# A graph network's scatter and gather loops on GpSimd written out, and its slab bounds taken from the histogram

**Trace summary.** How to read it: one execution, slowest core, us unless ns; L and a number is a source line. 1 busy time by engine, 2 the same in 40 slices (tenths; PEclk the granted TensorE clock), 3 DMA queues, 4 the chain that set the end, 5 groups by cost and what they waited for, 6 DMA issues and landing times. The chain is left out here.

```text
span 6424.2 us, 34309 instructions
## 1 busy us (share of the span) xinstructions
PE 2158.6 (34%) x10027; PEld 1129.0 (18%) x10027; DVE 1892.9 (29%) x3466; ACT 373.7 (6%) x584; POOL 3173.5 (49%) x3397
## 2 busy tenths in 40 slices
PE   0112542210122132599999999830000000000000
PEld 0111531100011011244444444410000000000000
DVE  9988973000000000011111111442222222222222
ACT  0100001000000000011111111310000000000000
POOL 0006777777777777300000000037777777777776
PEclk9555556555566566799999999975555555555555
DMA  9200000110211122477767777333333333333333
GB/s 429 124 26 17 0 0 20 40 40 0 64 57 40 40 80 80 112 239 221 235 219 243 232 226 234 132 128 102 95 102 96 101 101 96 102 95 102 95 102 88
DMA packets 544674, 731.70 MB, mean 114 GB/s; under 512 B 112421, under 2 KB 495014, under 8 KB 529270
## 3 DMA queue, kind: packets, MB, share of 16 engines
q1 hardware_dynamic: 440630, 540.43, 25.3%
q0 software_dynamic: 101984, 106.70, 7.1%
q10 hardware_dynamic: 2016, 84.02, 3.0%
HBM read 513.74 MB, written 217.20 MB: 114 GB/s over the span
## 5 line engine op out<-in xcount | busy, mean ns | idle before, releaser
L125 POOL DMA_INDIRECT scratch_counts<-cell_slots x1568 | 1552.4, 990 | 553.8 <-issue 473.4
L1344 POOL DMA_INDIRECT gathered<-scratch_table,table_index_slots x1568 | 1508.7, 962 | 549.8 <-issue 472.9
L920 PE MATMUL banks<-counts_window,m_parts 128*128 128x512 f16 (+1 forms) x6370 | 1351.6, 373 | 1188.6 <-DMA counts_window<-scratch_counts 1174.7
L1386 DVE SCALAR_TENSOR_TENSOR best<-best,cap_slots,gathered 128x128 f32<-128x128 f32 x1568 | 553.2, 353 | 1475.8 <-DMA gathered<-scratch_table,table_index_slots 1423.6
L920 PEld LDWEIGHTS banks<-counts_window,m_parts 128*128 128x128 f16 x6370 | 606.5, 99 | 1930.0 <-DMA counts_window<-scratch_counts 943.6
L1339 POOL COPY table_index_slots<-table_index 128x16 int32 (+1 forms) x98 | 20.2, 206 | 1596.0 <-ACTq L1301 1595.5
L1088 DVE SCALAR_TENSOR_TENSOR difference<-banks,packed,gate_r 128x512 f32<-128x512 f32 (+1 forms) x65 | 46.8, 719 | 2265.1 <-ACT gate_z L1004 2265.1
L1414 PE MATMUL banks<-identity,all_through_spread 128*128 128x128 f32 x1 | 0.5, 474 | 2092.0 <-DVE all_through_spread L1397 2092.0
L1414 PEld LDWEIGHTS banks<-identity,all_through_spread 128*128 128x128 f32 x1 | 0.2, 184 | 2092.2 <-DVE all_through_spread L1397 2092.2
L750 PE MATMUL banks<-one_hot_low,one_hot_high 128*64 128x128 bf16 x1536 | 183.8, 313 | 135.8 <-DVE one_hot_high L695 135.8
L492 POOL IOTA spare_cells<- 128x2048 int32 x1 | 1.8, 1835 | 453.7 <-POOLq L142 453.7
(11 more groups left out here) (232 smaller groups left out, 1888.8 us busy)
## 6 DMA issues: line engine op xcount, KB each, us to landing
counts_window<-scratch_counts SPq DMA_DIRECT2D x60, 3200.0 KB, 11.9
counts_window<-scratch_counts SPq DMA_DIRECT2D x60, 3072.0 KB, 11.5
scratch_maxima<-best SPq DMA_DIRECT2D x98, 1024.0 KB, 4.4
scratch_counts<-zeros ACTq DMA_DIRECT2D x13, 6272.0 KB, 99.6
scratch_counts<-cell_slots POOLq DMA_INDIRECT x1568
scratch_table<-table_rows SPq DMA_DIRECT2D x49, 512.0 KB, 2.6
gathered<-scratch_table,table_index_slots POOLq DMA_INDIRECT x1568
counts_window<-scratch_counts SPq DMA_DIRECT2D x5, 800.0 KB, 5.6
```

Of the source, the lines that this page charges most:

```text
L125: nc.gpsimd.indirect_dma_start(out=dram["counts"], out_offset=bass.IndirectOffsetOnAxis(ap=indices_of(slots[:, slot])[:, j:j + 1], axis=0) ...
L920: last = mm(psum[:, SUMS, :width], parts[t % 2][:, k, i, :], counts[:, k, :width], start=(k == 0 and i == 0), stop=(k == TILES - 1 and i = ...
L1344: nc.gpsimd.indirect_dma_start(out=rows[:, slot, j, :], out_offset=None, in_=dram["table"], in_offset=bass.IndirectOffsetOnAxis(ap=index_s ...
L1386: v.scalar_tensor_tensor(out=best[:, slot, j, :], in0=before, scalar=cap_slots[:, slot, j:j + 1], in1=rows[:, slot, j, :], op0=ALU.min, op ...
```

**Timings so far.**

| what | before |
|---|---|
| time, median of 3 runs | 6422.51 us |
| the profiled execution: its time, its span | 6425.98 us, 6424.2 us |
| GpSimd busy | 3173.5 us (49%) |
| VectorE busy | 1892.9 us (29%) |
| TensorE matmul busy | 2158.6 us (34%) |
| GpSimd's first and last start of the scatter | 518.4, 2653.0 us |
| between the two parts of the scatter, on GpSimd | last start 1005.31, next 1010.39 us |
| GpSimd's gather, first and last start | 4250.55, 6327.64 us |
| VectorE idle before the first work after the edges' description | 85.28 us |
| TensorE idle before the products with the counts, waiting for the counts' DMA | 1174.7 us of 1188.6 |
| VectorE idle before the running maximum, waiting for gathered rows | 1423.6 us of 1475.8 |

**Reference program.**

```python
# 6250 nodes, 128 features, 200000 edges sorted by dst; dst is 6250 * uniform ** 2, so low nodes have most edges
def step(h, w):                                   # 5 times
    m = h @ w
    agg = jax.ops.segment_sum(m[src], dst, num_segments=n_nodes)
    gi, gh = agg @ gru_wih.T + gru_bih, h @ gru_whh.T + gru_bhh
    ...                                           # GRU cell
    return ((1.0 - z) * n + z * h, None)
...
hw = jnp.einsum('ni,rio->rno', h, weight)         # 8 relations
msg = hw[rel, src] + bias[rel]
agg = jax.ops.segment_max(msg, dst, num_segments=n)
```

**Change tried.** GpSimd's two loops are written out: each indirect DMA reads its indices (and, in the scatter, its counts) at their own address, and the copies to slots, the wait for each copy and the helper semaphores are gone. The wait for the slab before the last stays. The 13 compares and sums over all sorted keys, and the load of those keys, are gone. In their place a matrix product of the histogram's sums per 128 nodes with a triangular matrix gives the edges through each 128 nodes, and every fourth of those is taken; the small arithmetic on the result is the same and comes at the end of VectorE's part of the stage.

```diff
@@ scatter_slabs
-    def slab(pair, slot, again):
-        if again:
-            pool.wait_ge(landed[slot], pair * (16 * SLAB) + first // 2 * (16 * SLAB))
-            held.take()
-        nc.gpsimd.tensor_copy(slots[:, slot], mem["cells"][:, bass.ds(pair * 2 + (slot + first), 1), :]
-                              .rearrange("p one w -> p (one w)")).then_inc(copied, 1)
-        pool.wait_ge(copied, pair * 2 + (slot + 1))
-        held.take()
+    indices, counts = indices_of(mem["cells"]), counts_of(mem["cells"])
+    for s in range(first, first + count):
+        slot = s % 2
+        if s >= first + 2:
+            pool.wait_ge(landed[slot], 16 * SLAB * (s // 2))
         for j in range(SLAB):
             nc.gpsimd.indirect_dma_start(
                 out=dram["counts"],
-                out_offset=bass.IndirectOffsetOnAxis(ap=indices_of(slots[:, slot])[:, j:j + 1], axis=0),
-                in_=counts_of(slots[:, slot])[:, j:j + 1], in_offset=None).then_inc(landed[slot], 16)
-    for slot in range(2):
-        slab(0, slot, False)
-    with pool.Fori(1, count // 2) as pair:
-        for slot in range(2):
-            slab(pair, slot, True)
+                out_offset=bass.IndirectOffsetOnAxis(ap=indices[:, s, j:j + 1], axis=0),
+                in_=counts[:, s, j:j + 1], in_offset=None).then_inc(landed[slot], 16)
@@ describe_edges, GpSimd and SyncE
+            nc.gpsimd.affine_select(out=below_or_at[:], in_=below[:], compare_op=ALU.is_ge, fill=0.0, base=0,
+                                    pattern=[[1, HIGH]], channel_multiplier=-1).then_inc(iotas, 1)
+            pool.wait_ge(iotas, 4)
...
-            sp.dma_start(sorted_keys[:].bitcast(I32), dram["keys"][1:1 + SORTED].rearrange("(p c) -> p c", p=P)).then_inc(sorted_in, 16)
@@ describe_edges, VectorE
-            dve.wait_ge(sorted_in, 16)
-            done(v.memset(ones_col[:], 1.0), windows_step)
-            for n in range(WINDOWS):
-                bound = np.array([FLOAT_BIT | ((n + 1) * WIN) << DST_SHIFT], np.int32)
-                settled(windows_step)
-                done(v.tensor_scalar(is_below[:], sorted_keys[:], float(bound.view(np.float32)[0]), None, ALU.is_lt), windows_step)
-                settled(windows_step)
-                done(v.tensor_reduce(window_below[:, n:n + 1], is_below[:], AX, ALU.add), windows_step)
...
+            dve.wait_ge(windows_summed, 1)
+            done(v.tensor_copy(slab_row[:], psum[0:1, BELOW, WIN // P - 1:WINDOWS * (WIN // P):WIN // P]), windows_step)
@@ describe_edges, TensorE
-            pe.wait_ge(windows_step.sem, marks["below"])
-            mm(psum[0:1, BELOW, 0:WINDOWS], ones_col[:], window_below[:], start=True, stop=True).then_inc(windows_summed, 1)
...
+            mm(psum[0:1, BELOW, 0:HIGH], last_col[:], below_or_at[:], start=True, stop=True).then_inc(windows_summed, 1)
@@ running_maximum, GpSimd
-            def gather(pair, slot, again):
-                if again:
-                    pool.wait_ge(slot_read[slot], pair)
-                nc.gpsimd.tensor_copy(index_slots[:, slot, :],
-                                      mem["table_index"][:, bass.ds(pair * (2 * SLAB) + slot * SLAB, SLAB)]).then_inc(copied, 1)
-                pool.wait_ge(copied, pair * 2 + (slot + 1))
-                held.take()
+            for s in range(SLABS):
+                slot = s % 2
+                if s >= 2:
+                    pool.wait_ge(slot_read[slot], s // 2)
                 for j in range(SLAB):
+                    edge = s * SLAB + j
                     nc.gpsimd.indirect_dma_start(
                         out=rows[:, slot, j, :], out_offset=None, in_=dram["table"],
-                        in_offset=bass.IndirectOffsetOnAxis(ap=index_slots[:, slot, j:j + 1], axis=0)).then_inc(gathered[slot], 16)
+                        in_offset=bass.IndirectOffsetOnAxis(ap=mem["table_index"][:, edge:edge + 1], axis=0)).then_inc(gathered[slot], 16)
```

More of the change, by code:

```diff
@@ L109, in scatter_slabs @@
     assert first % 2 == 0 and count % 2 == 0
-    slots = ctx.enter_context(nc.sbuf_tensor(f"cell_slots_{first}", [P, 2, BLOCK_WORDS], I32))
-    copied = ctx.enter_context(nc.semaphore(f"cells_copied_{first}"))
-    held = WaitHolder(nc, ctx, pool, f"slab_turns_{first}")
     landed = mem["landed"]
-    def slab(pair, slot, again):
-        if again:
-            pool.wait_ge(landed[slot], pair * (16 * SLAB) + first // 2 * (16 * SLAB))
-            held.take()
-        nc.gpsimd.tensor_copy(slots[:, slot], mem["cells"][:, bass.ds(pair * 2 + (slot + first), 1), :]
-                              .rearrange("p one w -> p (one w)")).then_inc(copied, 1)
-        pool.wait_ge(copied, pair * 2 + (slot + 1))
-        held.take()
+    indices, counts = indices_of(mem["cells"]), counts_of(mem["cells"])
[3 more added lines that the diff above has]
+            pool.wait_ge(landed[slot], 16 * SLAB * (s // 2))
         for j in range(SLAB):
@@ L573, in describe_edges @@
         below = sb("strictly_below", [HIGH, HIGH], F32)
+        below_or_at = sb("below_or_at", [HIGH, HIGH], F32)
         place_f = sb("last_place", [HIGH, P], F32)
@@ L579, in describe_edges @@
         no_run = sb("no_run_in", [P, 1], F32)
[L581 to L584, removed]
         slab_row = sb("slab_of_last_edge", [1, WINDOWS], I32)
-        keys_in, iotas, sorted_in = sem("keys_again_in"), sem("iotas"), sem("sorted_keys_in")
+        keys_in, iotas = sem("keys_again_in"), sem("iotas")
         windows_step, windows_summed = Count(sem("windows_counted")), sem("windows_summed")
-        marks = {}
         key_step = Count(sem("key_step"))
@@ L627, in settled @@
                 dve.wait_ge(count.sem, count.value)
-            dve.wait_ge(sorted_in, 16)
-            done(v.memset(ones_col[:], 1.0), windows_step)
-            for n in range(WINDOWS):
-                bound = np.array([FLOAT_BIT | ((n + 1) * WIN) << DST_SHIFT], np.int32)
-                settled(windows_step)
-                done(v.tensor_scalar(is_below[:], sorted_keys[:], float(bound.view(np.float32)[0]), None, ALU.is_lt), windows_step)
-                settled(windows_step)
-                done(v.tensor_reduce(window_below[:, n:n + 1], is_below[:], AX, ALU.add), windows_step)
[L638 to L657, removed]
+            dve.wait_ge(iotas, 5)
             done(v.tensor_copy(psum[:, IOTA, 0:P], iota_f[:]))
@@ L732, in _ @@
             ndone(v.tensor_copy(mem["node_place"][:], psum[:, SPARE, 0:TILES]))
+            dve.wait_ge(windows_summed, 1)
+            done(v.tensor_copy(slab_row[:], psum[0:1, BELOW, WIN // P - 1:WINDOWS * (WIN // P):WIN // P]), windows_step)
+            settled(windows_step)
+            done(v.tensor_scalar(slab_row[:], slab_row[:], SLAB_EDGE_BITS, None, ALU.logical_shift_right), windows_step)
+            settled(windows_step)
+            done(v.tensor_scalar(slab_row[:], slab_row[:], 1.0, float(SLABS - 1), ALU.max, ALU.min), windows_step)
+            settled(windows_step)
+            for slot in range(2):
+                needed = mem["needed"][:, slot, :]
+                done(v.tensor_scalar(needed, slab_row[:], float(2 - slot), None, ALU.add), windows_step)
+                settled(windows_step)
+                done(v.tensor_scalar(needed, needed, 1, None, ALU.logical_shift_right), windows_step)
+                settled(windows_step)
+                done(v.tensor_scalar(needed, needed, float(16 * SLAB), -1.0, ALU.mult, ALU.add), windows_step)
+            settled(windows_step)
         @block.tensor
@@ L1306, in sem @@
             return ctx.enter_context(nc.semaphore(name))
-        index_slots = sb("table_index_slots", [P, 2, SLAB], I32)
         cap_slots = sb("cap_slots", [P, 2, SLAB], F32)
@@ L1317, in running_maximum @@
         fixed = sb("run_in_maxima", [P, FEAT], F32)
-        copied = sem("table_index_copied")
         slot_read = [sem("gathered_read_0"), sem("gathered_read_1")]
@@ L1333, in _ @@
         def _(pool):
-            held = WaitHolder(nc, ctx, pool, "gather_turns")
-            def gather(pair, slot, again):
-                if again:
-                    pool.wait_ge(slot_read[slot], pair)
-                nc.gpsimd.tensor_copy(index_slots[:, slot, :],
-                                      mem["table_index"][:, bass.ds(pair * (2 * SLAB) + slot * SLAB, SLAB)]).then_inc(copied, 1)
-                pool.wait_ge(copied, pair * 2 + (slot + 1))
-                held.take()
+            for s in range(SLABS):
+                slot = s % 2
+                if s >= 2:
+                    pool.wait_ge(slot_read[slot], s // 2)
                 for j in range(SLAB):
+                    edge = s * SLAB + j
                     nc.gpsimd.indirect_dma_start(
                         out=rows[:, slot, j, :], out_offset=None, in_=dram["table"],
-                        in_offset=bass.IndirectOffsetOnAxis(ap=index_slots[:, slot, j:j + 1], axis=0)).then_inc(gathered[slot], 16)
[L1348 to L1352, removed]
```

(1 more changed line is left out.)

**Forecast.** The prediction took GpSimd to bound the kernel in all three stretches touched; savings of 138 + 13 + 15 = 166 us gave a forecast of 6256 us, between 6215 and 6290 us.

**After the run.** Faster: a run takes 2.8% less time than it did.

The changed kernel takes 6240.03 us (6239.06 to 6243.65, 4 runs), the kernel before 6421.72 us beside it: the ratio is 0.9718, 95% interval [0.9702, 0.9735], 182 us less. The profiled execution spans 6237.3 us, 186.9 us less than the one before.

A forecast was written before the change was run, and what follows sets the result against it.

The forecast's parts named there:

- GpSimd bounds all three stretches: Edges' description, first of five steps, running maximum: GpSimd's saving per slab should come off the end almost whole.
- Where slabs meet, 138 us: Scatter and gather: without copy and wait, meeting steps cost 0.73 and 0.69 us less, over 98 slabs each 138 us.
- VectorE's compares, 13 us: Window counting: 13 compares each held up a GpSimd indirect DMA, 2.00 us in place of 0.97; removal saves 13 us.
- Issue time above the steady gap, 15 of 54 us expected gone: Both loops: about 27 us each above the steady gap, probably loops' turns or fetched code; 15 us counted as gone.
- The strongest way to the other side: Written-out DMAs stall GpSimd's instruction fetch: 0.1 us before each of 3136 costs 314 us, giving 6586 us; slower: 0.05.

**Why the prediction was right, and where it was not.**

The forecast was 6256 us, between 6215 and 6290; measured were 6240.03. The saving, 182 us, was put at 166. The two terms that were read from single rows held to within a microsecond (138 and 13 us forecast, 139 and 12 measured). The third, 15 us, was wrong, and 31 us that came as well were not seen. These two partly cancel, so that the total came within 16 us is in part luck. And what made the largest term was mostly another thing than the forecast said.

**GpSimd bounds all three stretches: right.** What GpSimd's two loops saved reached the end of the kernel, since the stretches between them and behind them took the same (1597.6 and 1596.6 us from the last scatter to the first gather, 96.6 and 96.5 us from the last gather to the end).

**Where slabs meet, 138 us: the size was right, the cause was not.** The forecast said that "the copy and the wait for it" made the meeting step 2.00 and 1.94 us long, and that written out it would be like the others. It is (1.26 and 1.25 us), which took 139 us off the 193 meetings, apart from one disturbed step. But with the copies and their waits alone put back the kernel took 6300.0 us and its meeting steps were 1.46 and 1.43 us. With the helper's semaphore increment behind the wait for each copy put back too, and the scatter's other one, before the copy, which delays nothing, it took 6407.6 us, and the steps were 2.00 and 1.94 us. So the main cause of the measured outcome is that the increment is gone which GpSimd had to run, with nothing else to do, between the end of each copy and the next indirect DMA: 96 x 0.54 + 97 x 0.515 = 102 us of the 182 by the steps, 108 us by the times. Copy and wait were 37 us. The size held all the same because it was the difference between two steps of the kernel before, and the change took away all that stood between them. Why the increment takes half a microsecond there stays open. The step of the reading that failed was to take the whole gap behind the copy, 0.81 us, for the wait, because the row names the copy as its releaser; the row has no place for an instruction that isn't counted as busy.

**Writing out the loops as such: worth nothing that could be measured.** Written out, with copies and increments, the kernel took 6407.6 us; with its loops turning and the same histogram part, 6406.1 us. The change needed the loops written out to reach fixed addresses without slots; the gain is in what then fell away.

**VectorE's compares, 13 us: right.** With only the histogram part the kernel took 6406.1 us beside 6417.8, 12 us less, although VectorE's part of that stage ended some 85 us before GpSimd's. Not each of the 13 compares made a DMA of 2.00 us, as the forecast had it: 11 did (1.99 to 2.02 us), and the other two made one of 1.67 and one of 1.29 us, 12 us more than 0.97 each in all. The row of a compare (1.23 us from 529.47) and that of an indirect DMA of 2.00 us from 529.53 overlap; no DMA that started during one of the sums, 2.29 us each, was long. The Trainium skill, "SBUF — State Buffer", section "Who interferes with whom", says that `tensor_scalar` can enter a mode in which it locks GpSimd out of the ports that the two share, while `tensor_reduce` on trn2 never does; this case's trace agrees.

**Issue time above the steady gap, 15 of 54 us expected gone: wrong.** The forecast put it down to the loops' turns or to fetched code. It is made of pauses, at every 112th indirect DMA of each stretch, 13 in the scatter and 13 in the gather, before and after alike: 50.3 us in all before, 52.0 after. Loops of 32 indirect DMAs can't make a beat of 112; it stayed in six other variants of the kernel, with loops and without. The 54 us don't follow from the rounded figures either: 473 - 1470 x 0.30 is 32 us in each loop, not 27.

**Shorter steps inside a slab: not foreseen, 31 us.** Each indirect DMA follows the last 0.011 us (scatter) and 0.010 us (gather) sooner, which over 2940 steps is 31 us. It is the DMAs' own rows that are shorter (in the gather 0.950 us for 0.962 on the mean), while the gap between them is 0.30 us before and after. The cause stays open. All kernels that read from slots had the longer steps (1.272 and 1.258 us), but so had they in the gather at the end, whose code is the same in all (1.256 against 1.249 us), so the reading of slots alone doesn't explain it. It didn't come with the histogram part (1.272 us with that alone), and a single copy in the program didn't bring the longer steps back (1.262 us). One increment per slab without copies brought back a quarter of them (1.265 us).

**The strongest way to the other side, fetch of written-out code holding GpSimd up: did not happen.** An instruction queue moved 0.35 MB for 0.17 (0.17 with only the histogram part too, so this is the longer code), but the undisturbed steps became shorter, and written out with copies and increments the kernel took what its turning loops take. Single pauses in the second part of the scatter did grow, five of ten to between 3.2 and 4.5 us, where they had been 2.2 to 2.8; the others shrank to 1.7, and in all it was 4.3 us more there. The cause of that is open.

The sum by what was measured: 102 for the increments, 37 for copies and their waits, 12 for the compares, 31 for the shorter steps, -2 for the pauses and 2 for small things give 182 us.

**What to carry to other kernels.**

An instruction that the profile has no row for can be the larger part of a gap: where an engine is idle behind a short instruction of its own, list all that stands in the program between the two rows, and try the gap with each taken out. On an engine that bounds the kernel, put semaphore increments where work is still running in front of them, and not behind the wait for a copy just issued, and copy what the next round needs half a round ahead: the same copy cost 0.08 us there and 0.20 us when waited for at once, and 0.74 us with an increment behind the wait. Before a loop is written out for its overhead, measure that overhead; here it was nil.

**What the runs showed of the hardware that was not expected.**

- A separate semaphore increment on GpSimd behind the wait for its own copy, just issued, cost 0.53 us (0.81 us from the copy's end to the next start in place of 0.28); behind a wait met early, under a running indirect DMA, it left the gap at 0.30 us.
- Indirect DMAs of 128 cells or rows, one after the other, paused at every 112th, the first time before the 114th of a stretch: an issue gap of 1.5 to 4.5 us in place of 0.30, in each of the three stretches and in every kernel run. Why it is 112 stays open.
- The steady step of one and the same piece of code, the last gather, was 1.257 us in the kernel before and 1.249 us in the changed one. Differences of some 0.01 us per instruction between programs make 31 us over 2940 of them, and were of no use to a forecast.
- An indirect DMA's row tells of GpSimd's part only: in the kernel after, the gathers' rows are 0.95 us long, and the profile's page gives 2.5 us from issue to landing. The Trainium skill, "Perfetto Trace Analysis", section "DMA Instruction — SWDGE (GPSIMD)", says that the reported end is when the last of the DSPs has made its descriptors; these numbers agree with it.
